# A two-layer graph network on one core: tiles of 128 nodes instead of 120, and GpSimd's gathers written out

## The chip, the cores and the metric

The kernel runs on one core of a Trainium2 chip. The core has five engines that run their own instruction queues side by side: PE (TensorE, matrix products and transposes), DVE (VectorE), ACT (ScalarE), POOL (GpSimd, which here issues the gathers of rows by index) and SP (SyncE, which here issues the plain loads and stores). They are ordered by semaphores alone. The metric is device time in microseconds (us), the median of several runs.

## The reference

A graph with 100000 nodes of 128 features and 125000 edges: 12500 random pairs in both directions, and one self-loop per node, sorted by destination. Two edge convolutions stand one behind the other, with a row normalisation between them and a residual with layer norm behind them. Cut to what matters:

```python
def _edgeconv(x, src, dst, wa, ba, g, be, rm, rv, wb, bb):
    x_i = x[dst]
    x_j = x[src]
    m = jnp.concatenate([x_i, x_j - x_i], axis=-1)
    m = jax.nn.relu(m @ wa.T + ba)
    m = (m - rm) * (g * jax.lax.rsqrt(rv + BN_EPS)) + be
    m = m @ wb.T + bb
    return jax.ops.segment_sum(m, dst, num_segments=x.shape[0])

h = _edgeconv(x, src, dst, w1a, b1a, g1, be1, rm1, rv1, w1b, b1b)
h = jax.nn.relu(h)
h = h / jnp.maximum(jnp.linalg.norm(h, axis=-1, keepdims=True), NORM_EPS)
out = _layernorm(x + _edgeconv(h, src, dst, w2a, b2a, g2, be2, rm2, rv2, w2b, b2b))
```

For a self-loop the message needs the node's own row alone (its x_j - x_i is zero). So every node has a dense part (two matrix products of its own row), and only the 25000 other edges need gathered rows and a sum by destination.

## The kernel before

**Tiling.** A step takes STEP = 720 nodes: two halves (HALVES) of SUB = 360 nodes, each of three tiles (TILES) of PN = 120 nodes. Node number t + 3p of a half stands on partition p as its t-th row, so a load puts 3 x 128 numbers in a row on each of 120 partitions. A layer has 139 steps; the last one is moved back so that it ends at node 100000. Layer two begins when the last stores of layer one have landed, since its gathers may want any row.

**Edges.** Each half has SLOTS = 128 slots for edges that are not self-loops; slot 0 stays empty. Ahead of layer one, the kernel works out where in the sorted edge list each of the 278 halves begins. GpSimd fetches a window of WROWS = 5 rows of ROW = 125 edges for each half (L420), 128 halves to a set, three sets. ACT makes floats of them (L636), DVE's `pack` and `pack_rest` (L820 to L838) mask the edges of other halves and pack local destination and source in one word, and 16 rounds of "take the eight largest" (`take_max`, L845) and "strike them out" (`take_out`, L850 and L851) leave them in order. `unpack` and `fill_tables` (L879) turn them, through PE (L504), into the table `edge_idx` (128 slots x steps x 4: two halves, source and destination) and `edge_loc`. The first set is found before layer one starts. Sets two and three are found inside the steps of layer one, one `take_max` or `take_out` per step, in 64 steps.

**One step, engine by engine.** The engines' programs are written out by hand in loops over steps (`over_steps`), two buffers for everything:

- SP loads the nodes' rows `x_in`, in layer two the residual `res_in`, and stores `y_out`.
- GpSimd's `gather(i)` waits until the gathers into this buffer two steps ago have landed, copies the step's four index columns from the table to `idx_now` (L434), waits until PE has read the buffer (`gt_ps`) and until its own copy is done, and issues four indirect DMAs of 128 rows each (L441). The loop's counter is a register, so the copy is what brings a moving column of the table to a fixed place.
- PE turns the gathered rows (L523, into `ps_g`) and the node rows (L528, `x_in` against an identity of PN columns, into `ps_x`) of step i + 1, then does the first half's output products of step i: L568 (dense part, `act_t` as weights, f32, each instruction two records in the trace) and L575 (sum by destination: a one-hot tile in bf16 as weights, three parts of the messages). Then, for step i + 1, the edges' first products L536 and L537, the nodes' first products L544 (f32r, three products per half, 360 columns each), the messages' second products L552 and L555, and at last L568 and L575 of step i's second half.
- ACT copies `ps_g` (L645) and `ps_x` (L647, rounded to f32r: the high part), and has the relus L653, L660 and L662, in layer one also L670 and the root, in layer two the final normalisation L684.
- DVE takes the low part `ps_x` minus high part (L911), makes the one-hot tiles from the slots' local places (L919), splits the messages in three bf16 parts (L924, L928, L931), and has the row sums and norms (L938, L946, L983 in layer one; L956, L960, L968 in layer two).

L544 waits for L647 (`xh_made`) and L911 (`xl_made`) of its own step. These hand-overs, in PE's program:

```python
def step(i, slot):
    turn(i + 1, 1 - slot)                 # L523, L528
    node_products(i, slot, 0)             # L568, L575
    first_products(i + 1, 1 - slot)       # L536, L537, L544
    message_products(i + 1, 1 - slot)     # L552, L555
    node_products(i, slot, 1)             # L568, L575
```

A slow general path for edge lists that don't fit the slots stands behind everything; it isn't taken here. The functions that the change touches, and what calls them:

Of the kernel before, what the change touches and what calls it, by code (L numbers as in the profile page):

```python
# [18 lines left out]
ALU = mybir.AluOpType  # L19
# [11 lines left out]
PN = 120  # L31
# [6 lines left out]
WROWS = 5  # L38
# [14 lines left out]
def exists(i, back):  # L53

    return not isinstance(i, int) or i >= back


def gnn_kernel(nc, x, src, dst, weights, out):
# [29 lines left out]
    with ExitStack() as ctx:  # L88
        def sb(name, shape, dt=F32):
            return ctx.enter_context(nc.sbuf_tensor(name, shape, dt))  # L90
# [41 lines left out]
        win_a = sb("win_a", [128, SETS, WIN])  # L132
        win_b = sb("win_b", [128, SETS, WIN])
# [11 lines left out]
        idx_now = sb("idx_now", [128, 2, 4], I32)  # L145
# [86 lines left out]
        def layer(n):  # L232
            L = Layer(n, {what: sem(f"{what}_{n}") for what in (
                    "idx_staged", "gathers_begun",
# [167 lines left out]
        def _(pool):  # L402
# [22 lines left out]
            for L in layers:  # L425
                if L.n == 1:
                    pool.wait_ge(layers[0]["stored"][0], loads(LAST))
                    pool.wait_ge(layers[0]["stored"][1], loads(LAST - 1))

                def gather(i, slot):  # L430

                    if exists(i, 2):
                        pool.wait_ge(L["rows_gathered"][slot], slot_loads(i, slot) * 4 - 64)
                    nc.gpsimd.tensor_copy(idx_now[:, slot, :], edge_idx[:, bass.ds(i, 1), :].rearrange(  # L434
                        "p i k -> p (i k)")).then_inc(L["idx_staged"], 1)
                    if exists(i, 2):
                        pool.wait_ge(L["gt_ps"], i - 1)
                    pool.wait_ge(L["idx_staged"], i + 1)
                    pool.sem_inc(L["gathers_begun"], 1)
                    for k in range(4):  # L440
                        nc.gpsimd.indirect_dma_start(  # L441
                            out=gathered[:, slot, k, :], out_offset=None, in_=IN[L.n],
                            in_offset=bass.IndirectOffsetOnAxis(ap=idx_now[:, slot, k:k + 1], axis=0),
                        ).then_inc(L["rows_gathered"][slot], 16)

                if L.n == 0:
                    for s in range(SETS):
                        pool.wait_ge(index_made, 3 * s + 3)
                        over_steps(pool, gather, SET_STEPS * s, min(SET_STEPS * (s + 1), LAST))
                else:  # L450
                    over_steps(pool, gather)
                gather(LAST, 0)
# [288 lines left out]
        def _(dve):  # L741
# [78 lines left out]
            def pack(s):  # L820


                dve.wait_ge(win_as_floats, 2 * s + 2)

                link(V.tensor_tensor(win_a[:, s, 0:M], win_dst[:, s, 0:M], win_dst[:, s, 1:], ALU.is_equal))
                link(V.tensor_tensor(win_b[:, s, 0:M], win_dst[:, s, 0:M], win_src[:, s, 0:M], ALU.not_equal))
                link(V.tensor_tensor(win_a[:, s, 0:M], win_a[:, s, 0:M], win_b[:, s, 0:M], ALU.max))
                link(V.tensor_scalar(win_dst[:, s, 0:M], win_dst[:, s, 0:M], base_col[:, s:s + 1], None, ALU.subtract))

            def pack_rest(s):  # L830
                link(V.scalar_tensor_tensor(win_b[:, s, 0:M], win_dst[:, s, 0:M], 0.0, win_a[:, s, 0:M],
                                            ALU.is_ge, ALU.mult))
                link(V.scalar_tensor_tensor(win_a[:, s, 0:M], win_dst[:, s, 0:M], float(SUB), win_b[:, s, 0:M],
                                            ALU.is_lt, ALU.mult))
                V.scalar_tensor_tensor(win_dst_i[:, s, 0:M], win_dst[:, s, 0:M], 2049.0, win_a[:, s, 0:M],
                                       ALU.add, ALU.mult)
                link(V.tensor_tensor(win_src_i[:, s, 0:M], win_src[:, s, 0:M], win_a[:, s, 0:M], ALU.mult))
# [323 lines left out]
```

## Time and profile before

| | |
|---|---|
| time, median of 3 runs | 1819.77 us (1818.88 to 1820.53) |
| span of the profiled execution | 1817.8 us |
| that execution's mean granted TensorE clock | 0.989 |
| busy: PE, PE weight load, DVE, ACT, POOL | 92%, 85%, 88%, 71%, 66% |
| HBM read, written | 230.42 MB, 102.48 MB |

The span falls in four parts: about 100 us ahead of the first step, layer one up to about 938 us, a change of layer of some 30 us, and layer two to the end. Busy times are unions of the engine's instructions; a matmul's own duration is longer than the distance to the next, since matmuls follow each other in a pipeline. So the cost of a matmul is read from the distance of starts in the timeline, not from its mean duration.

### The profile page before, as it was taken

The page shows a single profiled execution, that of the slowest core. Times are in us where ns is not written, and L with a number is a line of the kernel's source. Part 1 is how long each engine was busy: PE and PEld are TensorE (multiplying, and loading weights), DVE is VectorE, ACT ScalarE, POOL GpSimd, SP SyncE. Part 2 cuts the span into 40 slices and gives each one's busy share as a digit, 9 for nine tenths or more (in the row PEclk, how much of TensorE's full clock was granted, in tenths as well). Part 3 has the DMA queues.
Part 4 walks back from the last instruction along what each step waited for, and adds up shares of the span by engine and source line. Part 5 has one row for each costly group of instructions (what it writes and reads, how often), then busy time and mean ns, then how long its engine had stood idle before and what let it go on. Part 6 is the DMA issues. An engine that isn't in the chain of part 4 may idle for free.

```text
span 1817.8 us, 50510 instructions
## 1 busy us (share of the span) xinstructions
PE 1673.1 (92%) x15335; PEld 1550.4 (85%) x15335; DVE 1596.0 (88%) x6709; ACT 1290.6 (71%) x2791; POOL 1192.1 (66%) x1431
## 2 busy tenths in 40 slices
PE   0089999999999999999969999999999999999995
PEld 0089998998989999899968999999999999998994
DVE  5889999999988888888858999999999999998995
ACT  1056666666666666666647888888888888888885
POOL 6266667776767677677736766766676667666661
PEclk9999999999999999999989999999999999999997
DMA  4056666666666666666647888888888888888884
GB/s 92 16 133 170 171 165 162 165 167 162 166 158 170 168 166 168 162 164 168 170 124 186 230 227 221 226 230 225 223 226 230 224 225 227 233 221 224 225 230 114
DMA packets 217299, 333.24 MB, mean 183 GB/s; under 512 B 31319, under 2 KB 198633, under 8 KB 217280
## 3 DMA queue, kind: packets, MB, share of 16 engines
q1 hardware_dynamic: 180736, 258.15, 52.1%
q0 software_dynamic: 36544, 74.87, 17.4%
q8 instruction: 8, 0.13, 0.0%
q14 instruction: 11, 0.09, 0.0%
HBM read 230.42 MB, written 102.48 MB: 183 GB/s over the span
## 4 chain that ended last, share of the span: by engine, by line
PE 75%; DMA 7%; issue 6%; POOL 5%; DVE 4%; ACT 1%; SPq 1%; POOLq 0%; DVEq 0%
PE ps_z L568 16%; PE ps_u L544 14%; PE ps_z L575 13%; PE ps_x L528 8%; PE ps_g L523 6%; PE ps_e L536 6%; PE ps_e L555 6%; PE ps_e L537 5%; POOL gathered L441 4%; DMA gathered<-h_dram,idx_now 3%; DMA gathered<-in_x_dram,idx_now 3%; PE ps_e L552 2%; DMA all_next_i<-in_dst_dram 1%; DVE packed L851 1%; DVE largest L845 1%
## 5 line engine op out<-in xcount | busy, mean ns | idle before, releaser
L441 POOL DMA_INDIRECT gathered<-in_x_dram,idx_now x556 | 551.7, 992 | 253.8 <-issue 126.3
L441 POOL DMA_INDIRECT gathered<-h_dram,idx_now x556 | 528.8, 951 | 267.3 <-issue 126.9
L568 PE MATMUL ps_z<-wp,act_t 128*120 128x128 f32 x3336 | 457.1, 273 | 0.1
L568 PEld LDWEIGHTS ps_z<-wp,act_t 128*120 128x120 f32 x3336 | 405.5, 184 | 0.4 <-ACT act_t L662 0.4
L575 PE MATMUL ps_z<-msg_part,onehot 128*120 128x128 bf16 x5004 | 371.2, 219 | 0.0
L684 ACT ACTIVATE y_out<-y_sum,shift,rinv 120x128 f32<-120x128 f32 x834 | 363.5, 490 | 0.9 <-DVE shift L990 0.9
L575 PEld LDWEIGHTS ps_z<-msg_part,onehot 128*120 128x120 bf16 x5004 | 352.9, 133 | 0.4 <-issue 0.2
L544 PE MATMUL ps_u<-x_part,wl_part 128*128 128x360 f32 x1668 | 341.1, 340 | 8.3 <-DVE x_part L911 7.6
L544 PEld LDWEIGHTS ps_u<-x_part,wl_part 128*128 128x128 f32 x1668 | 266.3, 188 | 72.4 <-issue 72.3
L911 DVE TENSOR_TENSOR x_part<-ps_x,x_part 128x720 fp32r<-128x720 f32 x278 | 251.0, 903 | 51.4 <-ACT x_part L647 44.6
L660 ACT ACTIVATE msg_part<-ps_e 128x256 bf16<-128x256 f32 x278 | 106.5, 383 | 214.0 <-PE ps_e L555 214.0
L662 ACT ACTIVATE act_t<-ps_u,cols 128x720 f32<-128x720 f32 x278 | 237.7, 855 | 0.0
L653 ACT ACTIVATE msg_t<-ps_e,cols 128x254 f32<-128x254 f32 x278 | 131.4, 473 | 126.1 <-PE ps_e L537 126.1
L528 PE MATMUL ps_x<-ident,x_in 120*128 120x120 f32 x1668 | 218.2, 266 | 0.0
L647 ACT ACTIVATE x_part<-ps_x 128x720 fp32r<-128x720 f32 x278 | 214.2, 771 | 4.1 <-PE ps_x L528 1.2
L645 ACT ACTIVATE g_t<-ps_g 128x512 f32<-128x512 f32 x278 | 164.9, 593 | 63.9 <-PE ps_g L523 62.9
L523 PE MATMUL ps_g<-ident,gathered 128*128 128x128 f32 x1112 | 171.3, 277 | 39.1 <-DMA gathered<-h_dram,idx_now 22.0
L924 DVE TENSOR_TENSOR msg_rest<-ps_e,msg_part 128x256 f32<-128x256 f32 x278 | 117.7, 423 | 94.7 <-ACT msg_part L660 91.6
L938 DVE CUSTOM_DVE_ANT_0 squares<-z_relu 120x128 f32<-120x128 f32 x834 | 197.9, 285 | 1.4 <-ACT z_relu L670 0.9
L960 DVE BATCH_NORM_STATS2 stats<-y_sum 120x6 f32<-120x128 f32 x834 | 189.0, 282 | 9.6
L919 DVE TENSOR_SCALAR onehot<-node_iota,loc_now 128x360 bf16<-128x360 f16 x556 | 194.9, 351 | 0.0
L528 PEld LDWEIGHTS ps_x<-ident,x_in 120*128 120x128 f32 x1668 | 185.1, 141 | 0.0
(127 smaller groups left out, 2330.4 us busy)
## 6 DMA issues: line engine op xcount, KB each, us to landing
x_in<-in_x_dram SPq DMA_DIRECT2D x139, 360.0 KB
h_dram<-y_out SPq DMA_DIRECT2D x139, 360.0 KB
x_in<-h_dram SPq DMA_DIRECT2D x139, 360.0 KB, 4.6
res_in<-in_x_dram SPq DMA_DIRECT2D x139, 360.0 KB
out_dram<-y_out SPq DMA_DIRECT2D x139, 360.0 KB
gathered<-in_x_dram,idx_now POOLq DMA_INDIRECT x556
gathered<-h_dram,idx_now POOLq DMA_INDIRECT x556
all_src_i<-in_src_dram SPq DMA_DIRECT2D x1, 488.3 KB
```

The costliest lines, as they stand in the source:

```text
L441: nc.gpsimd.indirect_dma_start(out=gathered[:, slot, k, :], out_offset=None, in_=IN[L.n], in_offset=bass.IndirectOffsetOnAxis(ap=idx_now[: ...
L523: last = nc.tensor.transpose(ps_g[:, k * SLOTS:(k + 1) * SLOTS], gathered[:, slot, k, :], ident[:])
L528: last = nc.tensor.transpose(ps_x[:, s, t * PN:(t + 1) * PN], x_in[:, slot, s, t * C:(t + 1) * C], ident[0:PN, 0:PN])
L544: last = nc.tensor.matmul(ps_u[:, s, 0:SUB], wl_part[:, n, w, :], x_part[:, slot, k, s * SUB:(s + 1) * SUB], start=(w + k == 0), stop=(w = ...
L568: nc.tensor.matmul(ps_z[0:PN, s, t * C:(t + 1) * C], act_t[:, slot, at:at + PN], wp[:, n, :], start=(t == 0), stop=False)
L575: last = nc.tensor.matmul(ps_z[0:PN, s, t * C:(t + 1) * C], onehot[:, slot, s, t * PN:(t + 1) * PN], msg_part[:, slot, k, s * C:(s + 1) * ...
L647: nc.scalar.activation(x_part[:, slot, 0, :].rearrange("p (s c) -> p s c", s=HALVES), ps_x[:, :, 0:SUB], ACT.Copy).then_inc(L["xh_made"], 1)
L662: nc.scalar.activation(act_t[:, slot, :].rearrange("p (s c) -> p s c", s=HALVES), ps_u[:, :, 0:SUB], ACT.Relu, bias=bias).then_inc(L["act_ ...
L684: last = nc.scalar.activation(y_out[:, slot, t, :], y_sum[:, slot, t, :], ACT.Identity, bias=shift[:, slot, t:t + 1], scale=rinv[:, slot, ...
L911: V.tensor_tensor(x_part[:, slot, 1, :].rearrange("p (s c) -> p s c", s=HALVES), ps_x[:, :, 0:SUB], x_part[:, slot, 0, :].bitcast(F32).rea ...
L919: V.tensor_scalar(onehot[:, slot, h, :], node_iota[:].rearrange("p t q -> p (t q)"), loc_now[:, slot, h:h + 1], None, ALU.is_equal).then_i ...
L938: last = V.tensor_tensor_reduce(squares[:, slot, t, :], z_relu[:, slot, t, :], z_relu[:, slot, t, :], 1.0, 0.0, ALU.mult, ALU.add, sumsq[: ...
```

## The change

Four edits. PN becomes 128: a tile fills all partitions, a half has 384 nodes, a step 768, a layer 131 steps. WROWS becomes 6, since a half with more nodes needs a longer window of edges (the kernel asks for SUB + SLOTS edges inside the window less one row: 512 of 625 now). Two scratch tiles of the packing lose their dimension of sets and are shared. And GpSimd's loop is written out: every step is a piece of straight-line program, its gathers name their columns of `edge_idx` directly, the copy `idx_now` with its wait goes, and so does the wait for the landing of the gathers two steps ago (PE has read that buffer when `gt_ps` comes, so they have landed).

```diff
--- before.py
+++ after.py
@@ -28,14 +28,14 @@
 LN_EPS = 1e-5
 NORM_EPS = 1e-12
 
-PN = 120
+PN = 128
 TILES = 3
 SUB = PN * TILES
 HALVES = 2
 STEP = SUB * HALVES
 SLOTS = 128
 ROW = 125
-WROWS = 5
+WROWS = 6
 WIN = ROW * WROWS
 
 
@@ -129,8 +129,8 @@
         win_dst_i = sb("win_dst_i", [128, SETS, WIN], I32)
         win_src = sb("win_src", [128, SETS, WIN])
         win_dst = sb("win_dst", [128, SETS, WIN])
-        win_a = sb("win_a", [128, SETS, WIN])
-        win_b = sb("win_b", [128, SETS, WIN])
+        win_a = sb("win_a", [128, WIN])
+        win_b = sb("win_b", [128, WIN])
         packed = sb("packed", [128, SETS, WIN - 1], I32)
         largest = sb("largest", [128, 8])
         found = sb("found", [128, SETS, 1 + SLOTS])
@@ -142,7 +142,6 @@
 
         x_in = sb("x_in", [PN, 2, HALVES, TILES * C])
         res_in = sb("res_in", [PN, 2, HALVES, TILES * C])
-        idx_now = sb("idx_now", [128, 2, 4], I32)
         loc_now = sb("loc_now", [128, 2, HALVES])
         gathered = sb("gathered", [128, 2, 4, C])
         x_part = sb("x_part", [128, 2, 2, STEP], F32R)
@@ -231,7 +230,7 @@
 
         def layer(n):
             L = Layer(n, {what: sem(f"{what}_{n}") for what in (
-                    "idx_staged", "gathers_begun",
+                    "gathers_begun",
                     "xt_ps", "gt_ps", "u_ps", "pre_ps", "mout_ps", "z0_ps", "z1_ps",
                     "xl_made", "loc_made", "onehot_made", "mout_made",
                     "mrest_made", "mmid_made", "stats_made", "sums_begun", "sums_min", "var_made",
@@ -429,27 +428,19 @@
 
                 def gather(i, slot):
 
-                    if exists(i, 2):
-                        pool.wait_ge(L["rows_gathered"][slot], slot_loads(i, slot) * 4 - 64)
-                    nc.gpsimd.tensor_copy(idx_now[:, slot, :], edge_idx[:, bass.ds(i, 1), :].rearrange(
-                        "p i k -> p (i k)")).then_inc(L["idx_staged"], 1)
-                    if exists(i, 2):
+                    if i >= 2:
                         pool.wait_ge(L["gt_ps"], i - 1)
-                    pool.wait_ge(L["idx_staged"], i + 1)
                     pool.sem_inc(L["gathers_begun"], 1)
                     for k in range(4):
                         nc.gpsimd.indirect_dma_start(
                             out=gathered[:, slot, k, :], out_offset=None, in_=IN[L.n],
-                            in_offset=bass.IndirectOffsetOnAxis(ap=idx_now[:, slot, k:k + 1], axis=0),
+                            in_offset=bass.IndirectOffsetOnAxis(ap=edge_idx[:, i, k:k + 1], axis=0),
                         ).then_inc(L["rows_gathered"][slot], 16)
 
-                if L.n == 0:
-                    for s in range(SETS):
-                        pool.wait_ge(index_made, 3 * s + 3)
-                        over_steps(pool, gather, SET_STEPS * s, min(SET_STEPS * (s + 1), LAST))
-                else:
-                    over_steps(pool, gather)
-                gather(LAST, 0)
+                for i in range(STEPS):
+                    if L.n == 0 and i % SET_STEPS == 0:
+                        pool.wait_ge(index_made, 3 * (i // SET_STEPS) + 3)
+                    gather(i, i % 2)
 
             with pool.If(takes_general_path(pool)):
                 for G in general:
@@ -822,19 +813,19 @@
 
                 dve.wait_ge(win_as_floats, 2 * s + 2)
 
-                link(V.tensor_tensor(win_a[:, s, 0:M], win_dst[:, s, 0:M], win_dst[:, s, 1:], ALU.is_equal))
-                link(V.tensor_tensor(win_b[:, s, 0:M], win_dst[:, s, 0:M], win_src[:, s, 0:M], ALU.not_equal))
-                link(V.tensor_tensor(win_a[:, s, 0:M], win_a[:, s, 0:M], win_b[:, s, 0:M], ALU.max))
+                link(V.tensor_tensor(win_a[:, 0:M], win_dst[:, s, 0:M], win_dst[:, s, 1:], ALU.is_equal))
+                link(V.tensor_tensor(win_b[:, 0:M], win_dst[:, s, 0:M], win_src[:, s, 0:M], ALU.not_equal))
+                link(V.tensor_tensor(win_a[:, 0:M], win_a[:, 0:M], win_b[:, 0:M], ALU.max))
                 link(V.tensor_scalar(win_dst[:, s, 0:M], win_dst[:, s, 0:M], base_col[:, s:s + 1], None, ALU.subtract))
 
             def pack_rest(s):
-                link(V.scalar_tensor_tensor(win_b[:, s, 0:M], win_dst[:, s, 0:M], 0.0, win_a[:, s, 0:M],
+                link(V.scalar_tensor_tensor(win_b[:, 0:M], win_dst[:, s, 0:M], 0.0, win_a[:, 0:M],
                                             ALU.is_ge, ALU.mult))
-                link(V.scalar_tensor_tensor(win_a[:, s, 0:M], win_dst[:, s, 0:M], float(SUB), win_b[:, s, 0:M],
+                link(V.scalar_tensor_tensor(win_a[:, 0:M], win_dst[:, s, 0:M], float(SUB), win_b[:, 0:M],
                                             ALU.is_lt, ALU.mult))
-                V.scalar_tensor_tensor(win_dst_i[:, s, 0:M], win_dst[:, s, 0:M], 2049.0, win_a[:, s, 0:M],
+                V.scalar_tensor_tensor(win_dst_i[:, s, 0:M], win_dst[:, s, 0:M], 2049.0, win_a[:, 0:M],
                                        ALU.add, ALU.mult)
-                link(V.tensor_tensor(win_src_i[:, s, 0:M], win_src[:, s, 0:M], win_a[:, s, 0:M], ALU.mult))
+                link(V.tensor_tensor(win_src_i[:, s, 0:M], win_src[:, s, 0:M], win_a[:, 0:M], ALU.mult))
                 V.scalar_tensor_tensor(packed[:, s, :], win_dst_i[:, s, 0:M], 17, win_src_i[:, s, 0:M],
                                        ALU.logical_shift_left, ALU.bitwise_or).then_inc(taken[s], 1)
 
```

## Rows read from the trace of the kernel before

**Rows 1.** The page's part 4: chain that ended last, by engine.

```profile
PE 75%; DMA 7%; issue 6%; POOL 5%; DVE 4%; ACT 1%; SPq 1%; POOLq 0%; DVEq 0%
```

**Rows 2.** Stretches: length, busy PE, PEld, DVE, ACT, POOL; clock, DMA share, GB/s.

```profile
510.00:780.00 270.00, 266.70 (x2461) 249.21 (x2460) 225.91 (x991) 182.56 (x357) 186.99 (x224) 0.99 0.66 165
1200.00:1500.00 300.00, 297.97 (x2726) 274.63 (x2725) 277.54 (x1192) 255.29 (x595) 202.81 (x248) 1.00 0.83 226
```

**Rows 3.** Timeline, one step of layer one: start us, us, engine, line, operation.

```profile
552.10 1.23 PE L544 MATMUL ps_u<-x_part,wl_part 128*128 128x360 f32 x6
553.17 0.28 PE L552 MATMUL ps_e<-v_rows,ones_bf 128*128 128x256 bf16 x1
553.29 0.61 PE L555 MATMUL ps_e<-wp,msg_t 128*128 128x128 f32 x4
553.74 0.82 PE L568 MATMUL ps_z<-wp,act_t 128*120 128x128 f32 x6
554.39 0.67 PE L575 MATMUL ps_z<-msg_part,onehot 128*120 128x128 bf16 x9
554.89 0.61 PE L523 MATMUL ps_g<-ident,gathered 128*128 128x128 f32 x4
555.34 0.78 PE L528 MATMUL ps_x<-ident,x_in 120*128 120x120 f32 x6
555.96 0.82 PE L568 MATMUL ps_z<-wp,act_t 128*120 128x128 f32 x6
...
558.01 1.24 PE L544 MATMUL ps_u<-x_part,wl_part 128*128 128x360 f32 x6
...
556.15 0.77 ACT L647 ACTIVATE x_part<-ps_x 128x720 fp32r<-128x720 f32 x1
...
556.96 0.91 DVE L911 TENSOR_TENSOR x_part<-ps_x,x_part 128x720 fp32r<-128x720 f32 x1
```

**Rows 4.** Timeline, PE in layer two: two L544 of consecutive steps.

```profile
1402.42 1.23 PE L544 MATMUL ps_u<-x_part,wl_part 128*128 128x360 f32 x6
...
1408.54 0.73 PE L544 MATMUL ps_u<-x_part,wl_part 128*128 128x360 f32 x3
```

**Rows 5.** Groups by line: busy us, mean ns of one, idle before.

```profile
L575 PEld LDWEIGHTS ps_z<-msg_part,onehot 128*120 128x120 bf16 x5004 | 352.9, 133 | 0.4 <-issue 0.2
...
L911 DVE TENSOR_TENSOR x_part<-ps_x,x_part 128x720 fp32r<-128x720 f32 x278 | 251.0, 903 | 51.4 <-ACT x_part L647 44.6 <-issue 1.1
...
L647 ACT ACTIVATE x_part<-ps_x 128x720 fp32r<-128x720 f32 x278 | 214.2, 771 | 4.1 <-PE ps_x L528 1.2
...
L645 ACT ACTIVATE g_t<-ps_g 128x512 f32<-128x512 f32 x278 | 164.9, 593 | 63.9 <-PE ps_g L523 62.9
...
L845 DVE MAX8 largest<-packed 128x8 f32<-128x624 f32 x48 | 38.7, 806 | 2.3 <-DVE packed L851 0.3
```

**Rows 6.** Timeline, POOL in layer one; in brackets the idle time before.

```profile
753.82 0.19 POOL L434 COPY idx_now<-edge_idx 128x4 int32 x1
754.82 1.10 POOL L441 DMA_INDIRECT gathered<-in_x_dram,idx_now  x1 [0.81 <-POOL idx_now L434]
...
759.74 0.19 POOL L434 COPY idx_now<-edge_idx 128x4 int32 x1
...
764.59 0.94 POOL L441 DMA_INDIRECT gathered<-in_x_dram,idx_now  x1 [2.76 <-issue]
```

**Rows 7.** Waits: who waited for whom, us in total, times, longest us.

```profile
POOL gathered L441 <- issue: 253.2, 752, 3.6
...
PE ps_g L523 <- DMA gathered<-h_dram,idx_now: 22.0, 11, 14.6
...
PE ps_g L523 <- DMA gathered<-in_x_dram,idx_now: 14.0, 4, 9.9
```

**Rows 8.** Timeline, DVE while sets are found: end of one step, start of the next.

```profile
256.90 0.17 DVE L946 TENSOR_SCALAR sumsq_min<-sumsq 120x6 f32<-120x6 f32 x1
257.22 0.91 DVE L911 TENSOR_TENSOR x_part<-ps_x,x_part 128x720 fp32r<-128x720 f32 x1
```

## The prediction

> **What bounds the kernel now.** I read the chain of work that ended last first: it stands on PE for 75%, and the rest is spread thin over gathers, GpSimd and "issue" [rows 1]. The stretches by engine agree: PE is busy 266.70 of 270 us in layer one and 297.97 of 300 us in layer two, at a granted clock of 0.99 and 1.00, so at the 2.4 GHz level, and DVE fills 277.54 of the 300 us of layer two [rows 2]. A busy PE is not yet a PE that sets the pace, so I went to one step of layer one in order of time [rows 3]. From one L544 to the next it takes 558.01 - 552.10 = 5.91 us. The order on PE is L544, L552, L555, L568 and L575 (second half of the old tile), then L523 and L528 (the next step's transposes), then L568 and L575 (first half), L536, L537, and L544 again.
>
> The next L544 is not simply next in line. ACT's copy L647 starts at 556.15, 0.03 us after L528's last matmul (555.34 + 0.78), DVE's subtraction L911 starts at 556.96, 0.04 us after that copy (556.15 + 0.77), and L544 starts at 558.01, 0.14 us after L911 (556.96 + 0.91). Three hand-overs without slack: **the step is a closed ring, L544 ... L528 on PE, then L647 on ACT, L911 on DVE, and back to L544.** The PE work of the other half of the tile lies beside L647 and L911 and just fits. In layer two the step is 1408.54 - 1402.42 = 6.12 us at this place, and L544 starts later behind L537, so there it waits still more for the same hand-over [rows 4].
>
> **Steps.** The step covers 2 x 3 x 128 = 768 nodes instead of 720, so 100000 nodes take 131 steps a layer instead of 139. At 5.91 us, eight steps fewer are 47.3 us in layer one; at about 5.98 us (between 5.91 and the 6.12 of [rows 4], nearer to the lower, since the two layers take nearly equal time) 47.8 us in layer two. Together **-95 us** before the steps grow.
>
> **What each step grows by.** Only what is in the ring counts.
> - L528 has six matmuls of 120 columns in (555.96 - 555.34) = 0.62 us, 103 ns each. L523 has the same operation at 128 columns: (555.34 - 554.89)/4 = 112 ns, its first included [rows 3]. By the ratio 128/120 it is 6.9 ns each, between 0 and 9; I take 6.9, six times: **+41 ns**.
> - L647 goes from 720 to 768 columns. 512 columns take 593 ns (L645), 720 take 771: 0.86 ns a column [rows 5], **+41 ns** (by plain ratio 51).
> - L911 likewise. From 806 ns for 624 columns (L845, another DVE operation on f32) and 903 for 720 it is 1.01 ns a column [rows 5], **+49 ns** (by plain ratio 60).
> - L544 streams 384 columns instead of 360. Six take 553.17 - 552.10 = 1.07 us, 178 ns each [rows 3]. If columns set that spacing it grows by up to 12 ns each, if the weight load (unchanged, 128 x 128) sets it, by nothing. I take 10.5, six times: **+63 ns**, between 0 and 71. I lean to the columns, since L568, which has weight loads of nearly the same size, comes every 108 ns, far under 178.
> - L568 loads 128 weight columns instead of 120. L555, with 128, comes every (553.74 - 553.29)/4 = 112 ns, L568 every (554.39 - 553.74)/6 = 108 ns [rows 3]. Six of its twelve records lie in the ring: **+14 ns**, between 0 and 30. The other six lie beside L647 and L911.
> - L575 streams 128 columns before and after, nine in 0.50 us: 56 ns each, while one weight load lasts 133 ns [rows 3, 5]. The loads lie beside the matmuls. Wider one-hot tiles cost nothing here.
>
> The sum is 41 + 41 + 49 + 63 + 14 = **208 ns a step**, and 131 x 2 x 0.208 = **+54.5 us**. All bounds on the low side give 131 ns (+34 us), all on the high side 253 ns (+66 us). If the L544 wait vanished, the ACT and DVE part would be covered and the cost of the sum is that of the first rival.
>
> **GpSimd.** Its step in layer one is 759.74 - 753.82 = 5.92 us from index copy to index copy, as long as PE's: a copy of 0.19, 0.81 of waiting for that copy, and four gathers in 759.74 - 754.82 = 4.92 us [rows 6]. So it has no slack, and a gap of 2.76 us inside a step (764.59, nothing that the trace shows releases it) can't be made good. There are about ten of these: 752 gaps without a releaser make 253.2 us, of which 752 x 0.30 would be 226, so 27 us belong to long ones [rows 7]. The change takes away the copy and the 0.81 us, about 1.0 us a step, and leaves four gathers, near 5.0 us. PE waited for gathered rows 14.0 + 22.0 us [rows 7]; the longest waits, 9.9 and 14.6 us, are the start and the change of layer, which leaves 11.5 us. I take **-7** (between 0 and -11.5): a long gap is partly absorbed by two buffers, not wholly. At the start the first two steps' gathers stand in the chain with a copy and its wait each, 1.0 us [rows 6]: -2. At the change of layer the same: -2. The wait on the earlier gathers' landing that goes with the copy was met whenever PE had read the buffer, so it adds nothing. GpSimd's program is now straight-line: 131 x 2 steps of some six instructions. Its fetching has no row of its own; I take 0, since 1.0 us a step covers it, and if it costs, it does so as in the last rival.
>
> The Trainium skill ("Runtime: NRT & Kernel Launch", section Instruction fetch mechanics) says that instructions are fetched ahead in order in blocks of 256 and that taken branches out of the window stall. By it some six blocks for 1600 instructions would be hidden, and no term above would change; a cost per instruction would contradict it. No row of the kernel before shows straight-line GpSimd code of this length.
>
> **Setup and finding.** Six rows of 125 edges instead of five: the row operations go from 624 to 749 columns. L845 takes 806 ns for 624 [rows 5], so about +130 ns (by 1.01 ns a column 126, by plain ratio 161). Ahead of the first gather stand 16 rounds of L845 and L851, 32 x 0.13 = 4.2 us, and nine operations of packing, 1.1 us; packing of the other sets lies mostly beside the first gathers, some 0.7 us not: **+6**. The two extra index loads per set lie beside the long load of the edge lists. Later sets are found inside 64 steps of layer one, one L845 or L851 a step. There DVE ends L946 at 256.90 + 0.17 and starts L911 at 257.22, so at most 0.15 us is spare [rows 8]. DVE gains 49 (L911), 34 (two one-hot tiles of 24 more columns) and 130, 213 ns against a ring that is 208 longer: it still fits, narrowly.
>
> **Sum:** the profiled execution's span was 1817.8 us, 2.0 under the median of 1819.77, and I carry the change to the median. -95 + 54.5 - 7 - 2 - 2 + 6 = -45.5, in round numbers **1774 us**.
>
> **Rivals.**
> *PE alone sets the step.* If L544 hardly waits, and the matching of the three hand-overs is chance, L647 and L911 cost nothing and all twelve records of L568 count: 41 + 63 + 28 = 132 ns a step, 20 us less: 1754 us. Against it: the same 0.14 us behind L911 in [rows 3] and the longer step of [rows 4].
> *DVE sets the finding steps.* If the 0.15 us is latency and not spare, 64 steps grow by another 0.13 us, 8.3 us; and if the gathers' gaps cost what they did, 7 more: 1789 us. For it: [rows 8] is tight.
> *GpSimd becomes the bound* (slower than before). The place is its straight-line program; the price is an unreleased gap like that of 2.76 us [rows 6], now from fetching. The rest of the run, 1819.8 less 278 steps near 5.95, is 165 us, so the time is as before when GpSimd's step reaches (1819.8 - 165)/262 = 6.3 us: four gathers (5.0) and 1.3 us of gap in each step. One whole gap a step, 7.76 us, gives 262 x 7.76 + 165 = 2198 us. Against it: now about ten such gaps come in 278 steps. By the section of the Trainium skill named above it would not happen.
> *The change doesn't do what it says*: a tile of 384 nodes with more than 127 edges beside the self-loops would send all of it to the slow general path, over milliseconds. In the lists that the reference draws the fullest such tile has 119, so this has no chance here.
>
> **Numbers.** Chances: 0.54 for the forecast, 0.16 for PE alone, 0.22 for DVE, 0.06 for GpSimd, 0.02 for about no change. The low bounds of the unknown terms (L544 and L568 nothing, gathers -11.5) give 1774 - 20 - 4.5 = 1749; the high ones (253 ns, gathers 0) give 1774 + 12 + 7 = 1793. Range 1747 to 1794. A measurement of this kernel tells 0.2% (3.6 us) from no change. Faster 0.92, same 0.02, slower 0.06.
>
> **What would show it.** In the profile after: 131 steps; L544 to L544 near 6.12 us in layer one; L647 near 812 ns, L911 near 952 ns, L528 near 109 ns and L544 near 11 ns more apart; L911 still followed by L544 after 0.14 us; no GpSimd copy, and GpSimd waiting for PE's L523 in most steps. The forecast is wrong if L544 keeps its spacing, if L911's end and L544's start come apart, or if GpSimd's gathers are followed by new gaps.

## The result, and the profile after

The changed kernel takes **1758.35 us** (median; 1757.41 to 1758.97) against 1819.99 us: ratio 0.9658, 95% interval 0.9644 to 0.9671. The forecast was 1774 us with a range of 1747 to 1794. So the direction and the range held, but the change brought 61.6 us where 45.5 were worked out. The profiled execution's span is 1757.0 us, 60.8 less than before.

Three readings first. The chain that ended last, by engine, in the kernel after (in the kernel before [rows 1] it was PE 75%, DMA 7%, issue 6%, POOL 5%):

```profile
PE 90%; DVE 5%; DMA 2%; issue 1%; ACT 1%; SPq 1%; POOL 0%; DVEq 0%; POOLq 0%
```

GpSimd and its transfers have all but left the chain. The same two stretches as in [rows 2] (length, busy PE, PEld, DVE, ACT, POOL; clock, DMA share, GB/s), after:

```profile
510.00:780.00 270.00, 266.65 (x2407) 244.81 (x2404) 225.13 (x979) 178.19 (x349) 173.30 (x174) 1.00 0.55 169
1200.00:1500.00 300.00, 300.00 (x2681) 273.69 (x2679) 274.17 (x1170) 254.26 (x585) 183.47 (x196) 1.00 0.78 235
```

PE was busy 297.97 of 300 us before and 300.00 now, at the same 2.4 GHz level. POOL is busy 183 us instead of 203. Now one step of layer one in order of time, after (start us, us, engine, line, operation; PE, ACT and DVE lines are 9 lower than before, so L535 is the former L544, L519 the former L528, L638 the former L647, L902 the former L911, L559 and L566 the former L568 and L575):

```profile
548.47 1.29 PE L535 MATMUL ps_u<-x_part,wl_part 128*128 128x384 f32 x6
549.60 0.28 PE L543 MATMUL ps_e<-v_rows,ones_bf 128*128 128x256 bf16 x1
...
551.78 0.82 PE L519 MATMUL ps_x<-ident,x_in 128*128 128x128 f32 x6
552.43 0.83 PE L559 MATMUL ps_z<-wp,act_t 128*128 128x128 f32 x6
553.10 0.67 PE L566 MATMUL ps_z<-msg_part,onehot 128*128 128x128 bf16 x9
553.61 0.65 PE L527 MATMUL ps_e<-g_t,wr_t 128*128 128x256 f32 x2
...
554.58 1.29 PE L535 MATMUL ps_u<-x_part,wl_part 128*128 128x384 f32 x6
...
552.63 0.81 ACT L638 ACTIVATE x_part<-ps_x 128x768 fp32r<-128x768 f32 x1
...
553.48 0.96 DVE L902 TENSOR_TENSOR x_part<-ps_x,x_part 128x768 fp32r<-128x768 f32 x1 [0.19 <-ACT x_part L638]
```

The ring of [rows 3] is there unchanged: L638 starts 0.03 us after L519's last matmul (551.78 + 0.82), L902 0.04 us after L638, and the next L535, at 554.58, 0.14 us after L902's end. From L535 to L535 it takes 554.58 - 548.47 = 6.11 us; it was 5.91. Nor is this one step alone: PE's product starts 0.12 to 0.17 us behind the end of DVE's subtraction in all 278 steps of the kernel before and in 99% of the 262 of the kernel after. The groups that answer to [rows 5] (busy us, mean ns of one, idle before):

```profile
L566 PEld LDWEIGHTS ps_z<-msg_part,onehot 128*128 128x128 bf16 x4716 | 308.4, 98 | 7.1 <-DVE onehot L910 0.6 <-issue 0.3
...
L902 DVE TENSOR_TENSOR x_part<-ps_x,x_part 128x768 fp32r<-128x768 f32 x262 | 250.8, 957 | 50.0 <-ACT x_part L638 43.4
...
L638 ACT ACTIVATE x_part<-ps_x 128x768 fp32r<-128x768 f32 x262 | 212.5, 811 | 8.9 <-PE ps_x L519 1.4
...
L836 DVE MAX8 largest<-packed 128x8 f32<-128x749 f32 x48 | 45.0, 937 | 2.3 <-DVE packed L842 0.3
```

And the waits that answer to [rows 7] (who waited for whom, us in total, times, longest us):

```profile
POOL gathered L435 <- PE ps_g L514: 321.5, 235, 6.3
POOL gathered L435 <- issue: 271.6, 811, 3.3
...
PE ps_g L514 <- DMA gathered<-h_dram,edge_idx: 13.1, 1, 13.1
...
PE ps_g L514 <- DMA gathered<-in_x_dram,edge_idx: 9.9, 1, 9.9
```

The trace books 235 waits of GpSimd for PE in 262 steps. In the kernel before it books 130 in 278:

```profile
POOL gathered L441 <- PE ps_g L523: 107.4, 130, 2.7
```

PE waits for gathered rows only once at the start and once at the change of layer. GpSimd's gaps without a releaser are still there: 271.6 - 811 x 0.30 = 28 us in long ones, as much as before (253.2 - 752 x 0.30 = 28). They no longer reach PE.

**Where the 60.8 us are.** L543 (the former L552) comes once a step, so its first and last start in each layer part the span. Before: 94.5 to 930.3 and 954.8 to 1791.0 us; after: 101.3 to 910.5 and 934.3 to 1734.6.

| part of the span | before | after | difference |
|---|---|---|---|
| ahead of the first | 94.5 | 101.3 | +6.8 |
| layer one | 835.8 | 809.2 | -26.6 |
| change of layer | 24.5 | 23.8 | -0.7 |
| layer two | 836.2 | 800.3 | -35.9 |
| behind the last | 26.8 | 22.4 | -4.4 |

The layers gained unequally. By the ring alone layer one would have gained 20 us (eight steps of 5.91 us less, 130 of 0.21 us more). So something else went away in both layers, and more of it in layer two. The experiments are about that.

### The profile page after: what moved, and what is told of

It is laid out like the page before. It is cut to its first block, busy times and chain, and to the rows that moved or that the text cites. A ratio compares the mean times of both kernels' runs of the same rounds, so it can differ in the third digit from the quotient of the medians.

```text
span 1757.0 us, 46348 instructions
## 1 busy us (share of the span) xinstructions
PE 1623.0 (92%) x14455; PEld 1482.1 (84%) x14455; DVE 1536.4 (87%) x6342; ACT 1228.4 (70%) x2631; POOL 1062.1 (60%) x1095
## 4 chain that ended last, share of the span: by engine, by line
PE 90%; DVE 5%; DMA 2%; issue 1%; ACT 1%; SPq 1%; POOL 0%; DVEq 0%; POOLq 0%
PE ps_z L559 19%; PE ps_u L535 18%; PE ps_z L566 15%; PE ps_x L519 10%; PE ps_e L527 7%; PE ps_g L514 7%; PE ps_e L546 7%; PE ps_e L528 6%; PE ps_e L543 2%; DMA all_next_i<-in_dst_dram 1%; DVE packed L842 1%; DVE largest L836 1%; POOL gathered L435 0%; DVE x_part L902 0%; DVE squares L929 0%
## 5 line engine op out<-in xcount | busy, mean ns | idle before, releaser
L435 POOL DMA_INDIRECT gathered<-in_x_dram,edge_idx x524 | 527.3, 1006 | 312.8 <-PE ps_g L514 150.8
L435 POOL DMA_INDIRECT gathered<-h_dram,edge_idx x524 | 495.1, 945 | 328.6 <-PE ps_g L514 170.6
L559 PE MATMUL ps_z<-wp,act_t 128*128 128x128 f32 x3144 | 438.1, 276 | 0.5 <-ACT act_t L653 0.3
L559 PEld LDWEIGHTS ps_z<-wp,act_t 128*128 128x128 f32 x3144 | 393.6, 192 | 1.4 <-ACT act_t L653 1.4
L566 PE MATMUL ps_z<-msg_part,onehot 128*128 128x128 bf16 x4716 | 349.2, 220 | 0.6 <-DVE msg_part L922 0.6
L535 PE MATMUL ps_u<-x_part,wl_part 128*128 128x384 f32 x1572 | 340.8, 352 | 8.1 <-DVE x_part L902 8.1
L675 ACT ACTIVATE y_out<-y_sum,shift,rinv 128x128 f32<-128x128 f32 x786 | 342.8, 490 | 0.9 <-DVE shift L981 0.9
L535 PEld LDWEIGHTS ps_u<-x_part,wl_part 128*128 128x128 f32 x1572 | 263.9, 189 | 83.5 <-issue 83.4
L566 PEld LDWEIGHTS ps_z<-msg_part,onehot 128*128 128x128 bf16 x4716 | 308.4, 98 | 7.1 <-DVE onehot L910 0.6
L902 DVE TENSOR_TENSOR x_part<-ps_x,x_part 128x768 fp32r<-128x768 f32 x262 | 250.8, 957 | 50.0 <-ACT x_part L638 43.4
L653 ACT ACTIVATE act_t<-ps_u,cols 128x768 f32<-128x768 f32 x262 | 234.7, 896 | 0.0
L638 ACT ACTIVATE x_part<-ps_x 128x768 fp32r<-128x768 f32 x262 | 212.5, 811 | 8.9 <-PE ps_x L519 1.4
L519 PE MATMUL ps_x<-ident,x_in 128*128 128x128 f32 x1572 | 215.8, 274 | 0.0
L519 PEld LDWEIGHTS ps_x<-ident,x_in 128*128 128x128 f32 x1572 | 181.6, 142 | 0.0
```

What stands on the lines that cost most here:

```text
L435: nc.gpsimd.indirect_dma_start(out=gathered[:, slot, k, :], out_offset=None, in_=IN[L.n], in_offset=bass.IndirectOffsetOnAxis(ap=edge_idx[ ...
L519: last = nc.tensor.transpose(ps_x[:, s, t * PN:(t + 1) * PN], x_in[:, slot, s, t * C:(t + 1) * C], ident[0:PN, 0:PN])
L535: last = nc.tensor.matmul(ps_u[:, s, 0:SUB], wl_part[:, n, w, :], x_part[:, slot, k, s * SUB:(s + 1) * SUB], start=(w + k == 0), stop=(w = ...
L559: nc.tensor.matmul(ps_z[0:PN, s, t * C:(t + 1) * C], act_t[:, slot, at:at + PN], wp[:, n, :], start=(t == 0), stop=False)
L566: last = nc.tensor.matmul(ps_z[0:PN, s, t * C:(t + 1) * C], onehot[:, slot, s, t * PN:(t + 1) * PN], msg_part[:, slot, k, s * C:(s + 1) * ...
L638: nc.scalar.activation(x_part[:, slot, 0, :].rearrange("p (s c) -> p s c", s=HALVES), ps_x[:, :, 0:SUB], ACT.Copy).then_inc(L["xh_made"], 1)
```

## The experiments

The kernel before ran beside each group of kernels: 1820.79 us beside the first four, 1820.0 beside the next four, 1822.72 beside the last three. Ratios are against these. Where a layer is given, it is first to last start of the same operation as in the table.

**The two parts apart.** First the tiles of 128 and six rows with GpSimd's old loop, its copy and both waits (main lines):

```diff
-                            in_offset=bass.IndirectOffsetOnAxis(ap=edge_idx[:, i, k:k + 1], axis=0),
+                            in_offset=bass.IndirectOffsetOnAxis(ap=idx_now[:, slot, k:k + 1], axis=0),
...
-                for i in range(STEPS):
...
-                    gather(i, i % 2)
+                if L.n == 0:
...
+                    over_steps(pool, gather)
+                gather(LAST, 0)
```

> Tiles of 128 nodes and six rows, but GpSimd's loop with its index copy as before. Theory one (the steps' excess over the ring, some 8 us in layer one and 11 us in layer two, came from GpSimd having no slack): a step of 6.11 us leaves GpSimd's 5.9 us only 0.2 us, so long gaps are still felt: 1764 to 1772 us, with uneven steps in layer two. Theory two (the excess went with the tiles, by wider loads or a longer step): 1758 to 1762 us, all steps of layer two at 6.16 us.

Measured: 1762.1 us, ratio 0.9677 [0.9661, 0.9693]. The tiles alone bring 58.7 of the 61.6 us. That is what the second theory gave; the first, GpSimd's spare time, had 1764 to 1772 us. Why it came out too high is said below. Second the written-out program alone, at 120 nodes, without copy and landing wait (main line):

```diff
-            in_offset=bass.IndirectOffsetOnAxis(ap=idx_now[:, slot, k:k + 1], axis=0)
+            in_offset=bass.IndirectOffsetOnAxis(ap=edge_idx[:, i, k:k + 1], axis=0)
```

> Tiles of 120 nodes and five rows as before, only GpSimd's program written out and reading the table. Theory one (GpSimd's lack of slack made the excess): layer one loses about 8 us of uneven steps, layer two about 10, start and change of layer 4: near 1800 us, with even steps of 5.91 and about 5.97 us. Theory two (it went with the tiles): only the start and the change of layer, near 1815 us. If straight-line fetching costs: over 1820 us.

Measured: 1802.72 us, 0.9906 [0.9889, 0.9923], 18.1 us less; layer one 828.5 (-7.3), layer two 826.0 (-10.2). PE's waits for gathered rows there:

```profile
PE ps_g L514 <- DMA gathered<-h_dram,edge_idx: 15.2, 4, 14.5
...
PE ps_g L514 <- DMA gathered<-in_x_dram,edge_idx: 10.0, 3, 9.1
```

They fell by 10.8 us, from 36.0 [rows 7] to 25.2, so the gain is larger than the waits that are booked. And 58.7 and 18.1 make 76.8 one by one and 61.6 together: **the parts overlap by 15 us.** The waits at the gathers in the kernel with the tiles alone say why:

```profile
POOL gathered L441 <- PE ps_g L523: 183.1, 162, 4.0
...
PE ps_g L523 <- DMA gathered<-h_dram,idx_now: 13.7, 2, 13.2
...
PE ps_g L523 <- DMA gathered<-in_x_dram,idx_now: 10.6, 1, 10.6
```

Its GpSimd still copies and waits. The 5.92 us from copy to copy in [rows 6] are more than it needs, though. Two of the four gathers last 1.10 and 1.01 us there where 0.94 is usual; the first of them starts at 754.82, inside a DVE operation that ends at 755.08 (the last section has more of these). Right behind the gap of 2.76 us, with every gather at its usual length, the same kernel before shows a step of 773.76 - 768.04 = 5.72 us:

```profile
768.04 0.19 POOL L434 COPY idx_now<-edge_idx 128x4 int32 x1
...
773.76 0.19 POOL L434 COPY idx_now<-edge_idx 128x4 int32 x1
```

So at a step of 5.91 us GpSimd has up to 0.2 us to spare, and a gap 2.5 us longer than the usual 0.30 takes some thirteen steps to make good. At 6.12 us it has up to 0.4 us to spare and needs six, and PE meets almost none.

**The copy kept in the changed kernel**, written out, with both of its waits:

```diff
+                    nc.gpsimd.tensor_copy(idx_now[:, slot, :], edge_idx[:, i, :]).then_inc(L["idx_staged"], 1)
+                    pool.wait_ge(L["idx_staged"], i + 1)
```

> The changed kernel with GpSimd written out, but each step's index copy kept, with its two waits. If the copy and its wait are what takes GpSimd's slack, this is like the loop with the copy: 1764 to 1772 us. If the loop's registers and branches were, it is like the changed kernel, within 3 us for the start and the change of layer: 1759 to 1762 us.

Measured: 1760.99 us, 0.9673 [0.9657, 0.9689], 2.6 us over the changed kernel (ratio 0.9658) with overlapping intervals. The 1764 to 1772 us that were expected if the copy and its wait took the slack did not come, again because up to 0.4 us a step are left. The loop costs nothing that could be told apart from the copy (1762.1).

**Six rows alone**, at 120 nodes, with the two scratch tiles shared as in the change:

```diff
-WROWS = 5
+WROWS = 6
```

> The kernel before with six rows of edges instead of five and nothing else (the two scratch tiles shared as in the change). Theory one: 32 row operations and nine of packing grow by 0.13 us each ahead of the first step, and some 0.7 us of the other packing: 1825 to 1827 us, and nothing in the finding steps, where DVE's 0.15 us spare covers 0.13. Rival (DVE sets the finding steps): 64 steps grow as well by up to 0.13 us, 1830 to 1835 us.

Measured: 1829.44 us, 1.0053 [1.0036, 1.007]: **+8.7 us**, 6.3 of them ahead of the first step, 1.8 in layer one. This is above the 1825 to 1827 us of the first theory and 0.6 us under the rival's lower end, so the parts must decide: the median of the first 64 steps, in which sets are found, stays at 5.91 us. So DVE's wider finding operations cost nothing that shows in them. The 6.3 us ahead of the first step are what the first theory has; the 1.8 us of layer one it has not, but the rival would have 8.3 there.

**Is it the ring?** At 120 nodes, an added DVE operation whose result nobody uses, in the ring ahead of L911:

```diff
                     dve.wait_ge(L["xh_made"], i + 1)
+                    V.tensor_tensor(all_flag[:, 0:128], all_src[:, 0:128], all_next[:, 0:128], ALU.add)
```

> The kernel before with one more DVE operation of 128 columns (about 0.2 us) between ACT's copy and DVE's subtraction, its result unused. If the ring is what sets a step and GpSimd's lack of slack makes the uneven steps: 278 x 0.2 = 56 us more, less some 16 us of uneven steps that a step longer than GpSimd's takes away, 1855 to 1862 us, with even steps of 6.11 us. If the uneven steps have nothing to do with the length of the step: 1872 to 1880 us. If PE alone sets the step: under 1830 us.

Measured: 1863.64 us, 1.0235 [1.0211, 1.0259], 1.6 us above the range of the first theory and well outside the other two. Its DVE and PE rows in layer one:

```profile
601.80 0.29 DVE L911 TENSOR_TENSOR all_flag<-all_src,all_next 125x128 f32<-125x128 f32 x1
602.01 0.90 DVE L912 TENSOR_TENSOR x_part<-ps_x,x_part 128x720 fp32r<-128x720 f32 x1
...
603.06 1.23 PE L544 MATMUL ps_u<-x_part,wl_part 128*128 128x360 f32 x6
...
609.17 1.23 PE L544 MATMUL ps_u<-x_part,wl_part 128*128 128x360 f32 x6
```

The subtraction starts 0.21 us later, and from L544 to L544 it takes 6.11 us instead of 5.91: the step is longer by the same amount, 0.206 us by the median in layer one. PE alone would have hidden that. But 278 x 0.206 is 57 us, and the time grew by 43.6. So 14 us came back elsewhere, as with the tiles: a longer step leaves GpSimd more time to spare.

**Shortening the ring.** In the changed kernel, the two products of L544 that need only the high part go first, and the wait for the low part stands ahead of the last:

```diff
-                    pe.wait_ge(L["xl_made"], i + 1)
-                    for w, k in ((0, 0), (0, 1), (1, 0)):
+                    for w, k in ((0, 0), (1, 0), (0, 1)):
+                        if k == 1:
+                            pe.wait_ge(L["xl_made"], i + 1)
```

> The changed kernel with the nodes' first products reordered: the four that need the high part alone first, and the wait for DVE's low part only ahead of the last two. Theory of the ring (L647's copy, L911's subtraction and the hand-over set each step): L544 starts up to 0.1 us sooner in layer one and 0.14 in layer two, 13 + 18 us: 1722 to 1740 us. Rival (PE alone sets the step): no change, 1755 to 1760 us.

Measured: **1715.99 us**, 0.9421 [0.9399, 0.9444], better than both kernels and 6 us under the range expected. The product L536 now starts before the subtraction L903 has ended (554.73 + 0.96 = 555.69), 0.25 us behind the start of L528 (DVE row, then PE rows of that kernel):

```profile
554.73 0.96 DVE L903 TENSOR_TENSOR x_part<-ps_x,x_part 128x768 fp32r<-128x768 f32 x1 [0.28 <-ACT x_part L639]
...
555.34 0.59 PE L528 MATMUL ps_e<-g_t,wd_t 128*128 128x256 f32 x2
...
555.59 1.41 PE L536 MATMUL ps_u<-x_part,wl_part 128*128 128x384 f32 x6
```

By the median the step falls from 6.12 to 5.99 us in layer one and from 6.16 to 5.98 in layer two, more than the 0.10 and 0.14 us expected. The same edit at 120 nodes with the old loop (the diff is the one above):

> The kernel before with the same reordering of the nodes' first products. If only the ring binds: 0.05 us a step in layer one and 0.11 in layer two, 1795 to 1800 us. If GpSimd's step of 5.92 us binds as well, the steps stay where they are: 1812 to 1820 us.

Measured: 1800.6 us, 0.9891 [0.9867, 0.9915], so GpSimd's 5.92 us did not hold the steps where they were. The usual step is 5.86 us in both layers; GpSimd needs 5.72 to 5.77, so little is left over, and what the layers lose beyond their median step is 21 and 14 us, where the kernel before loses 20 and 11. And with the written-out program too:

> Tiles of 120, GpSimd written out, and the reordering. With both the ring opened and GpSimd relieved, theory one has the steps at 5.85 and 5.86 us: 1776 to 1788 us. If the ring doesn't bind: near 1803 us as with GpSimd written out alone.

Measured: 1777.89 us, 0.976 [0.9737, 0.9784]. At a step of 5.85 us the written-out program is worth 22.7 us, where it brought 18.1 at 5.91. With tiles of 128, at 6.12, it brings some 3 (58.7 against 61.6 us with the tiles): the less time the step leaves GpSimd, the more its relief is worth.

**By what the written-out program gains its 18 us at 120 nodes.** Three kernels add something to it. The copy alone, its result unused, and nobody waiting for it:

```diff
+                    if i >= 2:
+                        pool.wait_ge(L["idx_staged"], i - 1)
+                    nc.gpsimd.tensor_copy(idx_now[:, 2 * L.n + slot, :], edge_idx[:, i, :]).then_inc(L["idx_staged"], 1)
```

> The written-out program on tiles of 120 nodes, with GpSimd's copy of the step's four index columns put back, but unused: the gathers read the table and nothing waits for the copy, so it costs GpSimd its 0.2 us and not the 1.0 us of copy and wait. What it tells apart is what the written-out program gained its 18 us by (1802.7 us with it against 1820.8 without). Theory one, GpSimd's spare time: its step was 5.92 us beside one of 5.91, now it has 0.9 us to spare and makes good every long gap between gathers; the copy alone takes 0.2 of the 0.9 away, so this kernel stays at 1801 to 1806. Theory two, the copy collides with DVE: in layer two of the kernel before, DVE's conversion to bf16 lasted 0.51 us instead of 0.27 beside a copy, and the subtraction that closes the step started late (0.081 us behind ACT's copy on the mean, 0.052 in the written-out kernel, 0.032 in layer one). Then the copy alone brings most of layer two's 10 us back: 1808 to 1814, and layer one stays.

Measured: 1806.18 us, 0.9914 [0.9898, 0.9931], at the upper end of the first theory; layer one 830.5, layer two 827.9, each 2 us over the written-out kernel. The copy with the wait for it:

```diff
+                    nc.gpsimd.tensor_copy(idx_now[:, slot, :], edge_idx[:, i, :]).then_inc(L["idx_staged"], 1)
                     if i >= 2:
                         pool.wait_ge(L["gt_ps"], i - 1)
+                    pool.wait_ge(L["idx_staged"], i + 1)
```

> As the last, with the wait for the copy put back too: GpSimd's step is again copy, 0.81 us of waiting and four gathers, 5.9 us, but written out, and the gathers still read the table. Theory one (GpSimd's spare time): it has nothing to spare again and the whole gain goes, 1815 to 1822. Theory two (collision with DVE): as the kernel with the copy alone, 1808 to 1814. If it were the loop itself that cost (its branches and registers), this kernel would stay near 1803.

Measured: 1820.67 us, 0.9987 [0.9977, 0.9997]; layer one 834.6, layer two 837.2, as in the kernel before (835.8 and 836.2). PE's waits for gathered rows are back too:

```profile
PE ps_g L517 <- DMA gathered<-h_dram,edge_idx: 22.9, 8, 14.6
...
PE ps_g L517 <- DMA gathered<-in_x_dram,edge_idx: 14.7, 6, 10.0
```

So it is not the loop and not the wait for the landing, both of which this kernel lacks, and the copy with whatever it collides with is 2 us a layer: **it is above all the 0.8 us of each step for which GpSimd waits for its own copy.** Twelve semaphore increments instead:

```diff
+                    for _ in range(12):
+                        pool.sem_inc(L["idx_staged"], 1)
```

> The written-out program on tiles of 120 nodes without any copy, but with twelve semaphore increments ahead of each step's gathers, which nobody waits for: they take GpSimd's time and touch no tile. [...] Theory one (spare time): the more of it goes, the more of the 18 us comes back; at a GpSimd step of 5.9 us 1815 to 1822, above it more, at 5.4 us 1803 to 1807. Theory two (collision): 1802 to 1804 whatever GpSimd's step is, so long as it stays under 5.9 us.

Measured: 1804.1 us, 0.9905 [0.9888, 0.9921], as without them. The run tells nothing between the theories: the shortest gaps between gathers stay at 0.30 us, those with the twelve increments among them, so the increments did not take GpSimd's time as expected.

## Why the forecast was right, and where it was off

**Right, and shown.** *The ring.* The forecast step grew by 208 ns; in layer one it grew from 5.910 to 6.120 us (median distances of L552 and of L543), by 210 ns. Its terms:

| term | forecast | measured |
|---|---|---|
| L638, one copy | 812 ns | 811 ns |
| L902, one subtraction | 952 ns | 957 ns |
| L519, per matmul | near 109 ns | (552.43 - 551.78)/6 = 108 ns |
| L535, per matmul | near 11 ns more | (549.60 - 548.47)/6 = 188 ns, from 178: 10 ns more |
| L559, per matmul | 108 to 112 ns or less | (553.10 - 552.43)/6 = 112 ns |
| L566, nothing | 56 ns | (553.61 - 553.10)/9 = 57 ns |
| L836, wider search | +130 ns | 937 - 806 = +131 ns |

*Fewer steps.* Eight at 5.91 and eight at 5.986 us (the mean step of layer two in the written-out kernel, 826.0/138) are 95.2 us; the forecast had 95. *PE alone sets the step* fell with the delayed ring and the reordered product. *DVE sets the finding steps* fell with six rows alone, whose finding steps stay at 5.91 us. *GpSimd becomes the bound* fell: its long gaps make 28 us after as before. And they are not from fetching: in every kernel here, looped or written out, they stand at the same gathers of each layer, the 114th, 226th, 338th and 450th, 112 gathers or 28 steps apart. What holds GpSimd there stays open. The instruction queue moved 21 packets instead of 11, 0.16 MB instead of 0.09. The Trainium skill ("Runtime: NRT & Kernel Launch", section Instruction fetch mechanics) says that instructions are fetched ahead in order; the trace agrees, as the straight-line program shows no long gap inside a step that the loop did not have.

**Off, by its steps.** Forecast -45.5, measured -60.8 between the profiled executions: a third more. Four terms were off, by -10, -5, +4 and -4.4:

- *The gathers' stalls: forecast -7 (0 to -11.5), measured -17.* Layer one loses 7 us and layer two 10 in the written-out kernel. Between the kernels before and after, the layers' time beyond their median steps fell by as much, from 20.2 and 10.6 us to 13.6 and none. Two steps failed here. "So it has no slack" took 5.92 us as what GpSimd needs, where an unhindered step is 5.72 (above): the slack was small, not nothing, which is why the longer step of the tiles was enough to give it most of what the written-out program gives. And "which leaves 11.5 us", the upper bound, counted only PE's waits that the trace books on gathered rows. These did fall, from 36.0 to 25.2 us in the written-out kernel. The other 6 to 7 us stood in places with other names. The largest single one is in layer one of the kernel before, behind a booked wait of 1.87 us: PE had stood idle, and from 772.16 to 775.57 us its granted clock was 0.50, the 1.2 GHz level (PE rows, then the stretch as in [rows 2]):

```profile
770.82 0.66 PE L523 MATMUL ps_g<-ident,gathered 128*128 128x128 f32 x4 [1.87 <-DMA gathered<-in_x_dram,idx_now]
...
771.93 1.26 PE L568 MATMUL ps_z<-wp,act_t 128*120 128x128 f32 x6
772.99 1.17 PE L575 MATMUL ps_z<-msg_part,onehot 128*120 128x128 bf16 x9
...
775.40 1.41 PE L544 MATMUL ps_u<-x_part,wl_part 128*128 128x360 f32 x6
...
772.20:775.50 3.30, 3.30 (x20) 3.03 (x18) 2.50 (x9) 1.29 (x3) 2.18 (x4) 0.50 0.57 151
```

  From L568 to L544 it takes 3.47 us there, 2.05 in [rows 3]: the wait of 1.87 us cost another 1.4 behind it. In the changed kernel the granted clock is 1.00 from 130 to 910 us, in the written-out one from 120 to 930. In layer two small delays are spread over many steps. L544 follows L537 there at a distance that varies (0.49, 0.66, 0.46 us in three steps running), and after the change it doesn't (0.52 and 0.53):

```profile
1359.80 0.59 PE L537 MATMUL ps_e<-g_t,wd_t 128*128 128x256 f32 x2
1360.29 1.22 PE L544 MATMUL ps_u<-x_part,wl_part 128*128 128x360 f32 x6
...
1365.78 0.59 PE L537 MATMUL ps_e<-g_t,wd_t 128*128 128x256 f32 x2
1366.44 1.23 PE L544 MATMUL ps_u<-x_part,wl_part 128*128 128x360 f32 x6
```

  The late L544 of 1366.44 follows a late L911, and that ran behind DVE's own row statistics L960, not behind ACT (DVE in the kernel before; L647 had ended at 1365.16). So in layer two PE does wait for the hand-over that the prediction named, but what comes before it in the ring is at times DVE's own queue and not ACT's copy. The cast L928 took 0.51 us in that step, where the mean is 0.29:

```profile
1363.24 0.51 DVE L928 CAST msg_part<-msg_rest 128x256 bf16<-128x256 f32 x1
...
1364.80 0.68 DVE L960 BATCH_NORM_STATS2 stats<-y_sum 120x6 f32<-120x128 f32 x3
1365.40 0.89 DVE L911 TENSOR_TENSOR x_part<-ps_x,x_part 128x720 fp32r<-128x720 f32 x1
```

  L911 starts more than 0.06 us behind L647's end in 60 of the 139 steps of this layer before, in 38 in the written-out kernel and in 2 of 131 after. DVE is busy 277.54 of 300 us there [rows 2], so a step that was upset may go on costing through DVE. At 120 nodes the kernel that puts GpSimd's wait for its copy back brings the whole gain of 18 us back; with tiles of 128 either edit would have brought most of it. Through which places each part passes is read from rows, not tried.
- *What each step grows by in layer two: forecast 208 ns, measured 6.156 - 5.986 = 170 ns by the mean step of the written-out kernel, 5 us less* (by the medians before and after 6.160 - 5.982 = 178). The forecast carried layer one's ring over. But in layer two of the kernel before L911 is often released by DVE's queue, as above, and the first part of any lengthening can go into that time; this is a reading, not tried.
- *Setup, start and change of layer: forecast +6 - 2 - 2, measured +6.8 - 0.7.* Six rows alone cost 8.3 us of span, 2.3 over the term. The copies and waits taken from the start and from the change of layer, -2 each in the forecast, show as 0.6 and 0.1 us in the written-out kernel's table of the span; the rest, as far as there is one, lies in the steps right behind, among the 17.
- *The end: not in the forecast, -4.4.* It goes with the tiles: 22.7 us with tiles alone, 26.4 with the written-out program alone. Most of it lies behind the last output operation: 1817.8 - (1801.95 + 2.41) = 13.4 us before, 1757.0 - (1744.64 + 2.41) = 9.95 after (the two last rows of ACT, before and after):

```profile
1801.95 2.41 ACT L684 ACTIVATE y_out<-y_sum,shift,rinv 120x128 f32<-120x128 f32 x6 [0.46 <-DVE shift L990]
```

```profile
1744.64 2.41 ACT L675 ACTIVATE y_out<-y_sum,shift,rinv 128x128 f32<-128x128 f32 x6 [0.46 <-DVE shift L981]
```

  What shortens that end stays open; it wasn't tried.

With these sizes the sum is -95.2 + 130 x (0.210 + 0.170) - 17 + 6.8 - 0.7 - 4.4 = -61 us.

The range held in part by luck. The gathers' term went past its bound of -11.5, and the low end of the ring, which was not needed, made up for it. That low end was not low enough either: the bounds of the ring, 131 and 253 ns, leave out the 0 to 9 ns for each of the six L528 and should be 90 and 266. In the finding steps the two one-hot tiles, reckoned at 34 ns more, took less, 333 ns each after 351 by the mean of all steps.

## What to carry to other kernels

Look for the closed ring across engines before counting busy time, and sum only what lies in it; then split an operation in the ring so that what needs only the early operand goes first. An engine whose own loop is nearly as long as the step passes on what upsets it, so read its own length from steps in which it waits for nobody, price its relief by what the layers lose beyond their usual step, not by the waits booked on it, and don't add up two edits that both give it slack.

## What the runs showed of the hardware that was not expected

A busy share can hide a wait in every step: PE shows 300.00 of 300 us busy in layer two, while the reordered product takes 0.17 us off each of its steps (6.156 to 5.984 by the mean).

A GpSimd gather can be held up by a DVE operation. In the kernel with the unused copy, 605.50 us is the start of a gather of 1.72 us where 0.94 is usual, and DVE's L978, which multiplies two SBUF operands, runs from 605.45 for 0.96 us (POOL, then DVE):

```profile
605.50 1.72 POOL L439 DMA_INDIRECT gathered<-in_x_dram,edge_idx  x1 [0.30 <-issue]
...
605.45 0.96 DVE L978 TENSOR_TENSOR y_out<-z_relu,rinv 120x768 f32<-120x768 f32 x1
```

The Trainium skill ("SBUF — State Buffer", section Who interferes with whom) says that such a DVE operation and a GpSimd instruction that reads SBUF exclude each other, the second waiting in full; the trace agrees, with 0.78 us of delay where the multiplication had 0.91 us left to run. It is no single case: in layer one of the changed kernel 117 gathers start inside that multiplication, and 116 of them take what is left of it plus 0.81 to 0.82 us.

A long gap of GpSimd comes every 112 of its gathers, in loops and in straight-line code alike (above).

One-hot weight loads of 128 columns last 98 ns, those of 120 columns 133 ns (rows above and [rows 5]). The matmuls' spacing stays at 56 to 57 ns, so nothing is gained by it.
